# The outputs of the first segment of a delta-rule scan are read by GpSimd, and VectorE updates the state in halves

**Profile.** How to read it: one execution, slowest core, us unless ns; L and a number is a source line. 1 busy time by engine, 2 the same in 40 slices (tenths; PEclk the granted TensorE clock), 3 DMA queues, 4 the chain that set the end, 5 groups by cost and what they waited for, 6 DMA issues and landing times.

```text
span 5718.3 us, 71459 instructions
## 1 busy us (share of the span) xinstructions
PE 3403.3 (60%) x20279; PEld 2390.1 (42%) x20372; DVE 4102.1 (72%) x10439; ACT 1954.4 (34%) x4743; POOL 1765.9 (31%) x2760
## 2 busy tenths in 40 slices
PE   6312053573536634163558878875888787877664
PEld 3101042353314523152435655543565455645554
DVE  1999988999899988998456646665666466745323
ACT  3111021232213311031236545553565455544232
POOL 1010013403451033503452224237221443154424
PEclk8555576797758966697779989987999899989787
DMA  1210001452215521363532334312233334333777
GB/s 48 116 41 7 0 21 44 124 169 81 76 51 165 152 65 57 106 191 105 174 114 83 97 105 130 104 51 79 86 94 90 111 115 121 107 112 106 216 227 209
DMA packets 429265, 593.40 MB, mean 104 GB/s; under 512 B 57680, under 2 KB 304080, under 8 KB 428752
## 3 DMA queue, kind: packets, MB, share of 16 engines
q1 hardware_dynamic: 379728, 454.55, 26.6%
q0 software_dynamic: 49152, 134.28, 7.1%
HBM read 378.89 MB, written 209.72 MB: 103 GB/s over the span
## 4 chain that ended last, share of the span: by engine, by line
DVE 42%; PE 30%; issue 12%; POOL 7%; ACT 5%; DMA 2%; another core or an unknown queue 1%; SPq 1%; DVEq 0%; ACTq 0%; POOLq 0%
PE psum L1048 5%; DVE rec L1112 5%; DVE rec L1114 4%; DVE skb L1117 4%; DVE rec L1125 4%; DVE rec L1128 4%; DVE region L1120 3%; DVE psum L1230 3%; PE psum L1056 3%; PE psum L958 3%; PE psum L906 2%; POOL xbuck L1695 2%; DVE acc L1397 2%; PE psum L944 2%; PE psum L946 2%
## 5 line engine op out<-in xcount | busy, mean ns | idle before, releaser
L1048 PE MATMUL psum<-xgT,w 128*128 128x128 f32 x5376 | 797.5, 296 | 81.5 <-issue 33.1
L1705 POOL DMA_INDIRECT yg<-ybuck,words x512 | 529.9, 1035 | 956.0 <-issue 618.1
L1048 PEld LDWEIGHTS psum<-xgT,w 128*128 128x128 f32 x5376 | 729.2, 209 | 136.2 <-issue 99.2
L1056 PE MATMUL psum<-w_w2T,hid 128*128 x1344 | 477.5, 440 | 384.8 <-DVE hid L1381 225.9
L1230 DVE CUSTOM_DVE_ANT_0 psum<-psum,xo 128x128 f32<-128x128 f32 (+3 forms) x1024 | 476.0, 518 | 159.7 <-PE psum L927 135.6
L1695 POOL DMA_INDIRECT xbuck<-srow,words x512 | 521.4, 1018 | 152.7 <-issue 129.3
L838 PE MATMUL psum<-w_ident,xn 128*128 128x128 f32 x512 | 108.5, 350 | 770.9 <-ACT xn L1414 759.5
L1577 ACT ACTIVATE xgT<-psum 128x256 f32<-128x256 f32 x672 | 256.7, 382 | 761.2 <-PE psum L1038 708.6
L1542 ACT ACTIVATE region<-psum 128x512 f32<-128x512 f32 (+3 forms) x1024 | 403.8, 437 | 326.6 <-PE psum L946 300.4
L1066 DVE SCALAR_TENSOR_TENSOR sil<-sil,psum 128x128 f32<-128x128 f32 (+1 forms) x472 | 139.3, 295 | 514.4 <-ACT sil L1586 390.6
L1676 POOL TENSOR_SCALAR_AFFINE_SELECT region<-region 128x128 f32<-128x128 f32 x1024 | 291.6, 299 | 673.8 <-ACT region L1542 657.9
(11 more groups left out here) (201 smaller groups left out, 7443.9 us busy)
## 6 DMA issues: line engine op xcount, KB each, us to landing
w<-in_w13T SPq DMA_DIRECT2D x672, 256.0 KB
xg<-xbuck SPq DMA_DIRECT2D x672, 128.0 KB
ybuck<-yrow SPq DMA_DIRECT2D x672, 128.0 KB
xbuck<-x SPq DMA_DIRECT2D x40, 512.0 KB, 5.3
x_scratch<-res SPq DMA_DIRECT2D x64, 256.0 KB
acc<-x_scratch SPq DMA_DIRECT2D x128, 128.0 KB
xbuck<-srow,words POOLq DMA_INDIRECT x512
yg<-ybuck,words POOLq DMA_INDIRECT x512
```

Of the source, the lines that this page charges most:

```text
L1048: o = e.matmul(psum[:, mi, half], w13[I % 3][:, k, half], xgT[I % 2][:, k, :], start=(k == 0), stop=(k == 1), skip_group_check=True)
L1056: o = e.matmul(psum[:, mi, 0:D], hid[hi][:, 0:128], w2T[:, bass.ds(expert.pop(I), 1), :].rearrange("p a b -> p (a b)"), start=True, stop=True)
L1705: e.indirect_dma_start(yg[y % 5], None, ybuck[g % 2][0:TILES_OF[g] * 128, :], bass.IndirectOffsetOnAxis(ap=posu[g % 2][:, J - ROWS0[g], k: ...
```

**Starting point.**

| | us |
|---|---|
| median of three runs | 5715.31 |
| profiled execution | 5719.6 |
| its span | 5718.3 |
| VectorE busy | 4102.1 (72%) |
| TensorE busy | 3403.3 (60%) |
| GpSimd busy | 1765.9 (31%) |
| VectorE's share of the chain that ended last | 42% |

**Task.**

```python
def _step(Sm, inputs):                      # Sm: (batch, head, 16, 16), starts at zero
    q_t, k_t, v_t, beta_t = inputs
    Sk = jnp.einsum('bhde,bhe->bhd', Sm, k_t)
    delta = v_t - Sk
    Sm = Sm + beta_t[..., None] * jnp.einsum('bhd,bhe->bhde', delta, k_t)
    o_t = jnp.einsum('bhde,bhe->bhd', Sm, q_t)
    return (Sm, o_t)
_, outputs = jax.lax.scan(_step, S0, (q, k, v, beta))
```

**Patch.** In segment 0, VectorE (`first_step`) does the update alone, as ten instructions of one group each (256 columns, or 16 for the subtraction), alternating between the groups. The state goes from one of four buffers to the next: S and the three expert weight buffers, which are not yet in use. GpSimd multiplies each new state by the query, and after every fourth step adds up the 16 products of all four by halving. Its products and sums lie in the memory of the w2 weights, so the load of these is put behind the segment. The closing multiply and reduction of the segment fall away. Segments 1 to 3 are as before.

```diff
         put("step_out", q)
+        if q == 0:
+            put("w2_setup")
...
+    states = [S] + [w.rearrange("p k m -> p (k m)").rearrange("p (g d e) -> p g d e", g=2, d=16) for w in w13]
+
+    flat_w2 = w2T[:, :, :].rearrange("p a d -> p (a d)")
+    products = within(flat_w2[:, 0:2048], [4, 2, 16, 16])
+    sums16, eights = within(flat_w2[:, 0:2048], [128, 16]), within(flat_w2[:, 2048:3072], [128, 8])
+    fours, twos = within(flat_w2[:, 3072:3584], [128, 4]), within(flat_w2[:, 3584:3840], [128, 2])
...
     def scan_at(q, t):
-        return 1 + 896 * q + (7 * t - 2 if t else 0)
+        if q == 0:
+            return 1 + 10 * t
+        return 1281 + 896 * (q - 1) + (7 * t - 2 if t else 0)
...
             elif name == "u_turn":
                 q, i, mi, mf = u
                 pe.wait_ge(s["scan"], scan_end(q))
+                pe.wait_ge(s["read"], 256)
...
+        def first_step(t, third):
+
+            c = scan_at(0, t)
+            old, new = states[t % 4], states[(t + 1) % 4]
+            if third == 0:
+                if t == 0:
+                    dv.wait_ge(s["lda"], 12)
+                    dv.wait_ge(s["ldd"], 12)
+                for g in range(2):
+                    dv.wait_ge(s["scan"], c + g - 1 if t else c)
+                    e.tensor_tensor(tk[:, g, :, :], old[:, g, :, :], bc(kq[:, g, t, 0:16], 1, 16),
+                                    ALU.mult).then_inc(s["scan"], 1)
+                for g in range(2):
+                    dv.wait_ge(s["scan"], c + 1 + g)
+                    e.tensor_reduce(skb[:, g, :], tk[:, g, :, :], AX.X, ALU.add).then_inc(s["scan"], 1)
+                for g in range(2):
+                    dv.wait_ge(s["scan"], c + 3 + g)
+                    e.tensor_tensor(ub[:, g, :], vo[:, g, t, :], skb[:, g, :], ALU.subtract).then_inc(s["scan"], 1)
+            elif third == 1:
+                for g in range(2):
+                    dv.wait_ge(s["scan"], c + 5 + g)
+                    e.tensor_tensor(tk[:, g, :, :], bc(ub[:, g, :], 2, 16), bc(kq[:, g, t, 0:16], 1, 16),
+                                    ALU.mult).then_inc(s["scan"], 1)
+            else:
+                if t >= 4:
+                    dv.wait_ge(s["read"], 8 * (t // 4 - 1) + t % 4 + 1)
+                for g in range(2):
+                    dv.wait_ge(s["scan"], c + 7 + g)
+                    e.tensor_tensor(new[:, g, :, :], old[:, g, :, :], tk[:, g, :, :], ALU.add).then_inc(s["scan"], 1)
...
+            elif name == "step":
+                q, t, third = u
+                if q == 0 and third == 2:
+                    c = 8 * (t // 4)
+                    po.wait_ge(s["scan"], scan_at(0, t + 1))
+                    po.wait_ge(s["read"], c)
+                    e.tensor_tensor(products[:, t % 4], states[(t + 1) % 4], bc(kq[:, :, t, 16:32], 2, 16),
+                                    ALU.mult).then_inc(s["read"], 1)
+                    if t % 4 == 3:
+                        po.wait_ge(s["read"], c + 4)
+                        e.tensor_tensor(eights, sums16[:, :, 0:8], sums16[:, :, 8:16], ALU.add).then_inc(s["read"], 1)
+                        po.wait_ge(s["read"], c + 5)
+                        e.tensor_tensor(fours, eights[:, :, 0:4], eights[:, :, 4:8], ALU.add).then_inc(s["read"], 1)
+                        po.wait_ge(s["read"], c + 6)
+                        e.tensor_tensor(twos, fours[:, :, 0:2], fours[:, :, 2:4], ALU.add).then_inc(s["read"], 1)
+                        po.wait_ge(s["read"], c + 7)
+                        pairs = twos.rearrange("p (t g d) e -> p t g d e", t=4, g=2)
+                        for g in range(2):
+                            o = e.tensor_tensor(vo[:, g, t - 3:t + 1, :], pairs[:, :, g, :, 0], pairs[:, :, g, :, 1], ALU.add)
+                        o.then_inc(s["read"], 1)
...
+            elif name == "w2_setup":
+                sp.wait_ge(s["read"], 256)
                 e.dma_start(whole(w2T), T["w2T"]).then_inc(s["d_ffn"], 16)
```

More of the change, by code:

```diff
@@ L814, in scan_at @@
     def scan_at(q, t):
-        return 1 + 896 * q + (7 * t - 2 if t else 0)
+        if q == 0:
+            return 1 + 10 * t
+        return 1281 + 896 * (q - 1) + (7 * t - 2 if t else 0)
     def scan_end(q):
-        return 1 + 896 * (q + 1)
+        return 1281 + 896 * q
     def rows_before(g, slot):
@@ L1097, in vector @@
                     dv.wait_ge(s["set"], 3)
+                    if q:
+                        dv.wait_ge(s["read"], 256)
                     if slot == 2:
@@ L1103, in vector @@
                 q, t, third = u
+                if q == 0:
+                    first_step(t, third)
+                    continue
                 c = scan_at(q, t)
@@ L1459, in scalar @@
                     ac.wait_ge(s["set"], 3)
-                    ac.wait_ge(s["scan"], 1 + 896 * q)
+                    ac.wait_ge(s["scan"], scan_at(q, 0))
+                    if q:
+                        ac.wait_ge(s["read"], 256)
                     if slot == 2:
```

**After the run.** Slower: a run takes 1.4% more time than it did.

The changed kernel took 5795.44 us (median of six runs, 5790.45 to 5811.8) beside 5717.43 us of the kernel before on the same chip: a ratio of 1.0137, 95% interval 1.0123 to 1.0151, so about 78 us slower. The profiled execution has a span of 5799.7 us.

A forecast was written before the change was run, and what follows sets the result against it. VectorE was taken to bound the first segment. Steps of 4.7 us against 4.07, times 128, lose 81 us, less 1.4 at the close: 5795 us, range 5715 to 5865, slower 0.85.

The forecast's parts named there:

- the w2 load behind the segment: After the first segment: the second weight load, moved there by the change, should be hidden; no time put on it.
- VectorE bounds the segment: First segment: seven chained VectorE instructions take 4.07 us a step; what 128 steps gain or lose reaches the end nearly whole.
- the new VectorE chain alone: First segment's step, VectorE undisturbed: eight halves of some 0.34 us plus 0.35 for subtractions and latency 0.22, 3.05 us.
- GpSimd's work: First segment: 3968 elements in four steps at 2.19 ns, 8.7 us or 2.2 a step; 2.45 estimated with nine starts.
- the reductions run beside GpSimd: First segment's steps: two-tensor-input operations on the two engines add up; only VectorE's reductions overlap GpSimd.
- the forecast step of 4.7: First segment: GpSimd 2.45, VectorE's six two-input halves 2.04, subtractions 0.2; together 4.7 us a step against 4.07.
- the fall of the closing multiply and reduction: End of the first segment: these two operations fall away, taking 1.4 us off the loss.
- a GpSimd operation of two elements: Kernel before: it lasted 1.14 us amid VectorE's multiplies, taken to show that VectorE also holds up GpSimd.
- The rival it named: First segment: engines interleave, VectorE keeps 3.05 us, a step loses 1.0 us, end about 5585 us; faster given 0.09.
- the forecast had 81: First segment's 128 steps: 0.63 us more each, 81 us lost.

The follow-up runs named there:

- The two middle kernels: Changed kernel with GpSimd's products and sums left out: 5538.98 us, ratio 0.9735; and with its products kept but the four sums left out: 5669.46 us, ratio 0.9969.

**Why the prediction was right, and which of its terms were off.**

**The cause.** The change is slower, 5795.44 us against 5717.43, because GpSimd's new multiplies and sums, which read tensors, and VectorE's instructions with two tensor inputs do not overlap: each waits until the other is done. In the first segment the undisturbed step of the new VectorE code takes 2.88 us, a good deal less than the 4.07 of before; but GpSimd's reading puts 1.85 us a step back on VectorE, and the mean of four steps becomes 4.73 (one of 4.03 behind the sums, two of 3.95, and one of 7.00 with the sums). With GpSimd's products and sums left out the kernel took 5538.98 us against 5689.56 of the kernel before beside it (ratio 0.9735). With them replaced by fills of about the same length, and all of VectorE's waits kept, it took 5552.85, and VectorE's pairs kept their 0.76 us beside a fill of 2.35. So neither the number of instructions, nor GpSimd's being busy, nor the waits between the two engines made the loss. Whether GpSimd's reading alone does it, without the arithmetic, no run shows.

The Trainium skill, SBUF — State Buffer, section "Who interferes with whom", states this rule: a VectorE instruction with two SBUF inputs contends with a GpSimd instruction that reads SBUF, not with one that only writes it, and a reduction does not contend. These traces agree on all three: a pair of multiplies of 1.82 instead of 0.76 us around a product, 0.75 to 0.76 beside a fill, and a pair of reductions of 0.73 inside a 2.38 us sum.

**The sum of the segment, by parts.** From its first multiply to the first transposition of its outputs the segment took 552.3 us before. Taking the outputs off VectorE and halving its work brought it to 403.4 (149 saved). The products on GpSimd brought it to 532.0 (129 lost), the sums to 635.6 (104 lost). The total is 83.3 us lost. (The two middle kernels were profiled beside other runs of the kernel before; an ordinary step with a product takes 3.95 us in both sets.) What follows the segment hardly changed: 5005.6 us against 5010.6, so the loss reached the end nearly whole, and the w2 load behind the segment was hidden, both as forecast.

**Point by point.**

- That VectorE bounds the segment and the loss passes through to the end: right.
- That the new VectorE chain alone would take 3.05 us a step: 2.88, 0.17 less. The forecast had put 0.34 us for each half; a pair of halves follows its predecessor after 0.67, which is right. The subtractions were sized at 0.35 with their latency, and took 0.21 (159.91 to 160.12): the next multiply starts 0.08 before the pair of subtractions, 0.29 long, has ended.
- That GpSimd's work is 2.45 us a step: alone, at the close of the segment, a product takes 1.26 and the sums 4.73, so 4 x 1.26 + 4.73 = 9.77 us for four steps, or 2.44.
- That the reductions run beside GpSimd in every step: only in the fourth. The product starts 0.17 us after the head multiplies and is done before the reductions begin (605.63 against 605.83), so in three of four steps nothing useful lies beside it. GpSimd's 2.44 us cost 1.85 of VectorE's time; the forecast had put 1.65. This error and the one of 0.17 above have opposite signs, and the forecast step of 4.7 met 4.73 by their cancelling.
- That the fall of the closing multiply and reduction brings 1.4 us: wrong. The last product and four sums stand alone behind the last update, 6.5 us (787.66 to 794.15) where the old pair took 1.5 (706.21 to 707.68). The close costs 5.0 us more.
- That a GpSimd operation of two elements, 1.14 us long amid VectorE's multiplies, showed the exclusion in the other direction: its size was over-read. At the start of the kernel before, where it meets no scan, the same operation took 0.70 to 0.73 us; it waited about 0.42, no longer than one VectorE instruction. The conclusion stands, by the 1.38 us of a product that takes 1.26 alone.
- The rival it named, that both engines interleave and the kernel ends at 5585 us, 130 below the kernel before, is near what happens when GpSimd's new work only writes: 137 us below. With reading it did not happen.

**Where the number was lucky.** The 128 steps took 78.2 us more than before (629.1 us from 158.57 to 787.66, against 550.9 from 155.34 to 706.21), where the forecast had 81. The close cost 5.0 more, where it had 1.4 less. What follows the segment took 5.0 less, which the forecast did not have and for which no run shows a reason. So 78 us came out against 79.6 forecast by terms that offset each other. The steps lost less than 128 x 0.66 = 84.5 us (4.73 less 4.07); some of VectorE's other work in the segment ran beside a product, as the reduction of 1.03 us at 623.01, behind which the pair of multiplies took 1.10 instead of 1.82. How much of the difference that makes was not added up.

**What to carry to other kernels.**

Work moved from VectorE to GpSimd is not taken off VectorE if, like the products and sums here, it reads tensors while VectorE runs instructions with two tensor inputs. Here GpSimd's 2.44 us a step cost VectorE 1.85, more than the 1.19 (4.07 less 2.88) that VectorE was spared. Before moving such work, find one spot in the trace where the two already meet, and add their times instead of taking the larger; one stretched instruction of the kernel before (4.92 us for one of 0.69, behind a GpSimd multiply of 4.49) priced this change. Take the length of an operation alone from a quiet stretch before calling the rest of it a wait, and count what stands alone at the end of the stretch: here the last product and sums, 6.5 us.

**What the runs showed that was not expected.**

GpSimd gets in between two VectorE instructions that could follow each other at once. Its product comes 0.17 us after the first of two independent halves has begun (604.08, 604.25) and lasts 1.38 us instead of 1.26, so it waits for no more than that half; the first half takes 0.42 us and the second 1.49, so the second waits for the product. In the ordinary steps of the timeline shown it is the same pair of multiplies that is stretched, to 1.82 us.

A fill on GpSimd of 2700 columns, 2.35 us, lengthened none of the VectorE pairs beside it, although it is as long as the sum of 1024 elements, beside which VectorE's pair of subtractions took 1.42 us more.
